# All fields gathered as 16 samples x 8 fields, 32x32 dots per sample, columns laid out by 32x64 copies, no engine loops

## The edit

A gather now fetches 8 fields of 16 samples, and four gathers make a block of 16 samples. Each gather is turned by itself, and ScalarE writes it into one buffer that holds the turned rows of all 512 samples, with the 32 fields of a sample next to each other. The dots are one 32x32 product for each sample and half of the 256 dimensions, in place of 64x64 products. Four blocks (64 samples) fill one PSUM bank; VectorE folds a bank at once, and a tile of one or two banks is laid out in z by 16 copies of 32x64 for each bank, eight on either engine. The tiles have 128, 128, 128, 64 and 64 samples, and the layers of a tile run in pieces during the blocks of the next. Slots for gathered rows go from 32 to 16. All loops are written out.

```diff
+SAMPLES = 512
+DIM = 256
+HALVES = DIM // P
+OCTET = 8
+OCTETS = FIELDS // OCTET
+BLOCK = P // OCTET
+BLOCKS = SAMPLES // BLOCK
+GATHERS = BLOCKS * OCTETS
+X_SLOTS = 16
+GROUP = P // FIELDS
+BLOCK_GROUPS = BLOCK // GROUP
+BANK_GROUPS = 16
+BANK_SAMPLES = BANK_GROUPS * GROUP
+BANK_BLOCKS = BANK_SAMPLES // BLOCK
+BANKS = SAMPLES // BANK_SAMPLES
 UPPER = FIELDS // 2
+QUADS = 4
 COLS = UPPER // QUADS
+TILE_BANKS = (2, 2, 2, 1, 1)
+TILES = len(TILE_BANKS)
+FIRST_BANK = tuple(sum(TILE_BANKS[:i]) for i in range(TILES))
...
-        x = sb("x", [P, TILE_GROUPS, dim])
-        xt = sb("xt", [P, XT_SLOTS, 2, halves, P])
...
+        x = sb("x", [P, X_SLOTS, DIM])
+        xt = sb("xt", [P, HALVES, SAMPLES, FIELDS])
         upper_sb = sb("upper_sb", [P, UPPER], I32)
+        merged = [sb(f"merged{i}", [P, BANK_GROUPS, UPPER]) for i in range(2)]
+        z = [sb(f"z{i}", [P, COLS, TILE]) for i in range(2)]
...
+        turned_ps = [ps(f"turned_ps{i}", [P, HALVES, 2 * P]) for i in range(2)]
+        dots_ps = [ps(f"dots_ps{i}", [P, BANK_GROUPS, FIELDS]) for i in range(2)]
+        wide_ps = [ps(f"wide_ps{i}", [P, 4, P]) for i in range(4)]
...
-            def gather_tile(t, first):
-                for k in range(TILE_GROUPS):
-                    if not first and k % 2 == 0:
-                        pool.wait_ge(turned, (t - 1) * TILE_PAIRS + k // 2 + 1)
-                        pool.nop(nofuse=True)
-                    if k % HALF_GROUPS == 0:
-                        pool.wait_ge(tile_rows_ready, t * 2 + k // HALF_GROUPS + 1)
-                        pool.nop(nofuse=True)
-                    landed = gathered[k // 2 if k < TILE_GROUPS - 2 else TILE_PAIRS - 1 + k % 2]
-                    nc.gpsimd.indirect_dma_start(
-                        x[:, k, :], None, tables,
-                        bass.IndirectOffsetOnAxis(tile_rows[:, k:k + 1], 0)).then_inc(landed, 16)
-            gather_tile(0, True)
-            with pool.Fori(1, n_tiles) as t:
-                gather_tile(t, False)
...
+            pool.wait_ge(rows_ready, 1)
+            for g in range(GATHERS):
+                if g >= X_SLOTS:
+                    pool.wait_ge(turned, g - X_SLOTS + 1)
+                nc.gpsimd.indirect_dma_start(
+                    x[:, g % X_SLOTS, :], None, tables,
+                    bass.IndirectOffsetOnAxis(rows_sb[:, g:g + 1], 0)).then_inc(gathered[g % X_SLOTS], 16)
...
+            def turn(g):
+                pe.wait_ge(gathered[g % X_SLOTS], (g // X_SLOTS + 1) * 16)
+                if g >= 2:
+                    pe.wait_ge(xt_ready, g - 1)
+                for h in range(HALVES):
+                    last_one = nc.tensor.transpose(turned_ps[g % 2][:, 0, h * P:(h + 1) * P],
+                                                   x[:, g % X_SLOTS, h * P:(h + 1) * P], ident[:, :])
+                last_one.then_inc(turned, 1)
+            def dots(b):
+                pe.wait_ge(xt_ready, OCTETS * (b + 1))
+                bank, at = divmod(b, BANK_BLOCKS)
+                if at == 0 and bank >= 2:
+                    pe.wait_ge(merged_ready, bank - 1)
+                for g in range(BLOCK_GROUPS):
+                    first = b * BLOCK + g * GROUP
+                    for h in range(HALVES):
+                        for s in range(GROUP):
+                            ins = xt[:, h, first + s, :]
+                            last_one = nc.tensor.matmul(
+                                dots_ps[bank % 2][s * FIELDS:(s + 1) * FIELDS, at * BLOCK_GROUPS + g, :],
+                                ins, ins, start=(h == 0), stop=(h == HALVES - 1))
+                last_one.then_inc(dots_done, 1)
...
-            def group_dots(p, q):
-                for h in range(halves):
-                    for u in range(2):
-                        part = slice(u * DUO, (u + 1) * DUO)
-                        rows = xt[:, p % XT_SLOTS, q, h, part]
-                        out = dots_ps[p // BATCH_PAIRS % 4][part, 2 * (p % BATCH_PAIRS) + q, :]
-                        last = nc.tensor.matmul(out, rows, rows, start=(h == 0), stop=(h == halves - 1))
-                return last
...
+            for t in range(TILES):
+                blocks = TILE_BANKS[t] * BANK_BLOCKS
+                for j in range(blocks):
+                    b = FIRST_BANK[t] * BANK_BLOCKS + j
+                    for o in range(OCTETS):
+                        turn(b * OCTETS + o)
+                    if t > 0 and j > 0:
+                        for piece in range((j - 1) * pieces // (blocks - 1), j * pieces // (blocks - 1)):
+                            layer(t - 1, piece)
+                    if b > 0:
+                        dots(b - 1)
+            dots(BLOCKS - 1)
+            for piece in range(pieces):
+                layer(last, piece)
...
+        pieces = [(s, q) for s in range(GROUP) for q in range(QUADS)]
+        by_dve, by_act = pieces[:8], pieces[8:]
+        def lay_out(engine_copy, t, share):
+            for k in range(TILE_BANKS[t]):
+                source = merged[(FIRST_BANK[t] + k) % 2]
+                zb = z[t % 2][:, :, k * BANK_SAMPLES:(k + 1) * BANK_SAMPLES].rearrange(
+                    "p c (g s) -> p s g c", s=GROUP)
+                for s, q in share:
+                    last_one = engine_copy(zb[q * FIELDS:(q + 1) * FIELDS, s, :, :],
+                                           source[s * FIELDS:(s + 1) * FIELDS, :, q * COLS:(q + 1) * COLS])
+            return last_one
...
-        blocks = [(s, q) for s in range(PER_GROUP) for q in range(QUADS)]
-        share_dve, share_act = blocks[:9], blocks[9:]
-        def lay_out(engine_copy, b, in_last, share):
-            start = (b * BATCH + HALF) % TILE
-            to = z_last if in_last and b >= BATCHES // 2 else z
-            zb = to[:, :, start:start + BATCH].rearrange("p c (g s) -> p s g c", s=PER_GROUP)
-            for s, q in share:
-                last = engine_copy(zb[q * FIELDS:(q + 1) * FIELDS, s, :, :],
-                                   merged[b % 2][s * FIELDS:(s + 1) * FIELDS, :, s % 2, q * COLS:(q + 1) * COLS])
-            return last
...
+            def copy_turned(g):
+                act.wait_ge(turned, g + 1)
+                b, o = divmod(g, OCTETS)
+                to = xt[:, :, b * BLOCK:(b + 1) * BLOCK, o * OCTET:(o + 1) * OCTET]
+                source = turned_ps[g % 2][:, 0, :].rearrange("p (h s f) -> p h s f", h=HALVES, f=OCTET)
+                nc.scalar.copy(to, source).then_inc(xt_ready, 1)
+            def lay_out_tile(t):
+                act.wait_ge(merged_ready, FIRST_BANK[t] + TILE_BANKS[t])
+                if t >= 2:
+                    act.wait_ge(l1_done, t - 1)
+                lay_out(nc.scalar.copy, t, by_act).then_inc(z_by_act, 1)
+            for t in range(TILES):
+                first = FIRST_BANK[t] * BANK_BLOCKS
+                for g in range(first * OCTETS, (first + TILE_BANKS[t] * BANK_BLOCKS) * OCTETS):
+                    copy_turned(g)
+                    if t > 0 and g == (first + 1) * OCTETS - 1:
+                        lay_out_tile(t - 1)
+            lay_out_tile(last)
...
+            def merge(k):
+                t = max(i for i in range(TILES) if FIRST_BANK[i] <= k)
+                dve.wait_ge(dots_done, (k + 1) * BANK_BLOCKS)
+                if k >= 2:
+                    before = max(i for i in range(TILES) if FIRST_BANK[i] <= k - 2)
+                    dve.wait_ge(z_by_act, before + 1)
+                    dve.wait_ge(z_by_dve, before + 1)
+                columns_of = dots_ps[k % 2]
+                nc.vector.stream_shuffle(merged[k % 2][:, :, :], columns_of[:, :, 0:UPPER], rotation).then_inc(shuffled, 1)
+                dve.wait_ge(shuffled, k + 1)
+                nc.vector.copy_predicated(merged[k % 2][:, :, :], upper_places,
+                                          columns_of[:, :, UPPER:]).then_inc(merged_ready, 1)
+            def lay_out_tile(t):
+                dve.wait_ge(merged_ready, FIRST_BANK[t] + TILE_BANKS[t])
+                if t >= 2:
+                    dve.wait_ge(l1_done, t - 1)
+                lay_out(nc.vector.tensor_copy, t, by_dve).then_inc(z_by_dve, 1)
...
+            for t in range(TILES):
+                if t > 0:
+                    relu1(t - 1)
+                if TILE_BANKS[t] == 2:
+                    merge(FIRST_BANK[t])
+                if t > 0:
+                    relu2(t - 1)
+                    store_y(t - 1)
+                merge(FIRST_BANK[t] + TILE_BANKS[t] - 1)
+                lay_out_tile(t)
+            relu1(last)
+            relu2(last)
+            store_y(last)
...
+    base = np.tile(base.reshape(OCTETS, OCTET).T, (BLOCK, 1))
+    rows = ids.reshape(BLOCKS, BLOCK, OCTETS, OCTET)
+    rows = rows.transpose(1, 3, 0, 2).reshape(P, GATHERS)
```

More of the change, by code:

```diff
@@ L135, in build, with tile_samples, tile_start, h1_out @@
         y_ready = sem("y_ready")
[L136 to L140, removed]
         y_stored = sem("y_stored")
         block = ctx.enter_context(nc.Block())
```

(171 more changed lines are left out.)

256 lines of the change are left out of this document (30 added, 226 removed).

## The program it belongs to

```python
e = jnp.stack([tbl_0[ids[:, 0]], ..., tbl_31[ids[:, 31]]], axis=1)   # (512, 32, 256)
iu, ju = jnp.triu_indices(32, k=1)
z = jnp.einsum('bnd,bmd->bnm', e, e)[:, iu, ju]                      # (512, 496)
h = jnp.concatenate([z, dense_ctx], axis=1)                          # (512, 512)
h = jnp.maximum(h @ W_top1 + b_top1, 0.0)                            # (512, 512)
h = jnp.maximum(h @ W_top2 + b_top2, 0.0)                            # (512, 256)
y = h @ W_top3                                                       # (512, 1)
```

## Baseline

| what | value |
|---|---|
| three timed runs, us | 178.29, 177.35, 183.14 (median 178.29) |
| span of the profiled execution, us | 181.6 |
| busy: TensorE / VectorE / ScalarE / GpSimd, us | 132.5 / 82.0 / 87.6 / 122.2 |
| matmul instructions of the dots | 1024, 48.8 us busy |
| copies to z on VectorE / ScalarE | 288 / 224 |
| mean granted TensorE clock | 0.906 |
| chain that ended last | GpSimd 32%, TensorE 29%, issue 15%, DMA 13%, VectorE 7% |

### One profiled run, no edit

The page is one execution under the profiler, slowest core; times in us unless marked ns, Lnnn a source line. Parts: engine busy times, 40 slices in busy tenths (PEclk is TensorE's granted clock), DMA queues, the critical chain, the costliest instruction groups (busy, mean ns, idle before and its releaser), DMA issues.

```text
span 181.6 us, 4622 instructions
## 1 busy us (share of the span) xinstructions
PE 132.5 (73%) x1636; PEld 106.6 (59%) x1636; DVE 82.0 (45%) x410; ACT 87.6 (48%) x296; POOL 122.2 (67%) x134
## 2 busy tenths in 40 slices
PE   0037868999629867898649658999529666799975
PEld 0035746778517645786527447889307545588775
DVE  1000856005981864007963663007973873204663
ACT  0015758223871957125584856116763954414640
POOL 2777777777777777777777777777777777771000
PEclk9999987999985999999987997899957999657999
DMA  4943433334434333333343333433334334331000
GB/s 117 336 118 97 117 99 105 114 95 116 107 100 116 98 107 112 96 114 108 101 116 95 107 109 93 116 104 98 114 95 113 110 92 117 100 106 58 4 0 4
DMA packets 7063, 18.72 MB, mean 103 GB/s; under 512 B 2532, under 2 KB 2660, under 8 KB 6919
## 3 DMA queue, kind: packets, MB, share of 16 engines
q0 software_dynamic: 6144, 16.79, 32.1%
q1 hardware_dynamic: 902, 1.73, 2.8%
HBM read 18.50 MB, written 0.00 MB: 102 GB/s over the span
## 4 chain that ended last, share of the span: by engine, by line
POOL 32%; PE 29%; issue 15%; DMA 13%; DVE 7%; ACT 2%; POOLq 1%; DVEq 0%; ACTq 0%
POOL x L180 32%; DMA x<-tables,tile_rows 12%; PE xt_ps L206 10%; PE dots_ps L228 8%; PE h_ps L263 7%; DVE z L356 3%; PE h_ps L256 2%; PE dots_ps L320 1%; DMA ids_sb<-ids 1%; DVE merged L428 1%; DVE z_last L356 1%; PE h_ps L282 1%; DVE merged L423 1%; ACT z_last L356 1%; ACT xt L387 1%
## 5 line engine op out<-in xcount | busy, mean ns | idle before, releaser
L180 POOL DMA_INDIRECT x<-tables,tile_rows x128 | 121.5, 949 | 41.2 <-issue 33.5
L206 PE MATMUL xt_ps<-ident,x 128*128 128x128 f32 x256 | 47.8, 316 | 32.9 <-DMA x<-tables,tile_rows 30.2
L387 ACT COPY xt<-xt_ps 128x512 f32<-128x512 f32 x63 | 36.5, 586 | 68.3 <-PE xt_ps L206 67.9
L206 PEld LDWEIGHTS xt_ps<-ident,x 128*128 128x128 f32 x256 | 30.8, 156 | 39.9 <-DMA x<-tables,tile_rows 21.9
L228 PE MATMUL dots_ps<-xt 128*64 128x64 f32 x1024 | 48.8, 245 | 4.3 <-ACT xt L387 3.5
L356 DVE COPY z<-merged 32x16 f32<-32x16 f32 x252 | 49.3, 196 | 4.0
L228 PEld LDWEIGHTS dots_ps<-xt 128*64 128x64 f32 x1024 | 39.7, 153 | 16.5 <-issue 7.8
L356 ACT COPY z<-merged 32x16 f32<-32x16 f32 x196 | 42.2, 215 | 5.1 <-DVE merged L428 2.5
L263 PE MATMUL h_ps<-z,w_sb 128*128 128x128 f32 x128 | 22.9, 312 | 0.7 <-ACT z L356 0.6
L423 DVE LOAD_MASK_SELECT merged<-dots_ps x32 | 0.3, 10 | 48.2 <-PE dots_ps L228 45.2
L263 PEld LDWEIGHTS h_ps<-z,w_sb 128*128 128x128 f32 x128 | 18.8, 214 | 3.0 <-DVE z L356 0.9
(11 more groups left out here) (35 smaller groups left out, 23.0 us busy)
## 6 DMA issues: line engine op xcount, KB each, us to landing
x<-tables,tile_rows POOLq DMA_INDIRECT x128, 2.8
w_sb<-w_slots SPq DMA_DIRECT2D x1, 1024.0 KB
w_sb<-w SPq DMA_DIRECT2D x1, 512.0 KB
ids_sb<-ids SPq DMA_DIRECT2D x1, 64.5 KB, 1.9
dense_sb<-dense SPq DMA_DIRECT2D x1, 38.2 KB
w_dense_sb<-w_dense SPq DMA_DIRECT2D x1, 34.0 KB
upper_sb<-upper SPq DMA_DIRECT2D x1, 8.0 KB, 1.8
b_sb<-b SPq DMA_DIRECT2D x1, 1.0 KB
```

The source lines that it names most:

```text
L180: nc.gpsimd.indirect_dma_start(x[:, k, :], None, tables, bass.IndirectOffsetOnAxis(tile_rows[:, k:k + 1], 0)).then_inc(landed, 16)
L206: last = nc.tensor.transpose(out[:, q, h, :], x[:, 2 * p + q, h * P:(h + 1) * P], ident[:, :])
L387: nc.scalar.copy(xt[:, p % XT_SLOTS, :, :, :], xt_ps[p % 2][:, :, :, :]).then_inc(xt_ready, 1)
```

## A guess before measuring

GpSimd's gathers set the floor and the tail decides: last turn 167.4, y copied at 181.7 against 179.9 before; 4.7 us regained goes on coarser last work, plus 1.8: 178.3 + 1.8 = 180.0 us, range 176.3 to 185.5.

## On the chip

The edit cost 8.2% of the run time.

The changed kernel is slower: 192.61 and 192.62 us, against 177.35 to 178.29 us before, a ratio of 1.0818 with an interval of 1.0753 to 1.0884. Now and then an execution of either kernel is some per cent longer, and the ratio leaves those out (here 197.4 and 197.5 us, and 183.1 before). The time lies above the predicted range.

A forecast was written before the change was run, and what follows sets the result against it.

The forecast's parts named there:

- The pace of GpSimd: Gathers on GpSimd: still 128, about 1.25 us from start to start, the last landing at about 167.0; this floor stays.
- The dots: TensorE's dot instructions: twice as many, half as wide, about 30 ns each; a block of 64 takes 1.9 us.
- The copies are off the path until the end: VectorE's and ScalarE's copies, 288 and 224 becoming 64 each, were claimed not to bound the time before the end.
- TensorE should just keep up: TensorE's 4.4 us of work fits the 5.0 us of four gathers, so the last rows turn at about 167.4.
- a risk near the end: Opposite risk: TensorE, with less slack, falls to half clock and comes three or more us late; no separate chance given.
- 4.7 us of lateness: Before the change, TensorE turned its last rows at 171.7, 4.7 us after landing; the change was to regain this.
- The end: After the last turn: older layers 2.2 us, dots 3.8, merge 1.2, copies 2.0, start 0.3, layers and y 4.8.

## Afterwards

### Why the prediction was wrong

The measured 192.6 us against the forecast 180.0 come from these steps.

**The main cause.** The changed kernel makes its copies to z for a whole tile at once, 16 copies in 4.97 us on ScalarE, and TensorE has to wait for them; it then works off its backlog at half clock, and its last layers run at half clock too. With seven of eight of these copies left out, on VectorE and ScalarE and for all tiles but the last, the kernel took 185.8 us in place of 192.6, so the bursts cost 6.8 of the 14.6 us lost. The half clock of the last layers is 2.8 more: 183.0 with TensorE's waits at the end filled as well with useless matmuls. Some 5 us remain to the 178.0 of before.

Most of the price of the bursts is the clock. With all copies made and only the end filled, the kernel took 191.5 us; with the waits at the bursts filled too, which keeps the bursts and gives TensorE more to do, it took 186.2; with the end filled and the copies left out, 183.0. So of 8.5 us, 5.3 come back with the clock and 3.2 are the hold-up itself.

**The pace of GpSimd** was right. The gathers kept their 949 ns and 0.3 between, and ended 0.8 us sooner than before. This floor stayed and did not bound the end.

**The dots** were sized at 30 ns each, 1.9 us for 64 of them. At full clock 64 took 0.76 us (12 ns each) and 1.08 at half clock; all 2048 took 30.7 us where the 1024 wider ones took 48.8. The Trainium skill, TensorE: Matmul & The Clock Gate, section on packing small matmuls, says that matmuls on different column strips of the array run concurrently; four samples stand side by side here, and the trace agrees. The error was on the safe side and hid the real one: TensorE had work to spare and was late all the same.

**"The copies are off the path until the end"** was the step that failed. Their sum did fall, from 512 copies to 128. But ScalarE also empties the turned rows, and there are only two PSUM buffers for them, each for one gather, where each of the two before held two. Before, it made 7 copies (1.6 us) at a time; now it makes 16 (4.97 us, the time of four gathers). No run tried larger buffers with the bursts in place, so what their halving adds stays open. I had summed the busy time and not asked how long the engine is away in one piece, nor what stands behind it in program order. TensorE's turns waited 5.1, 5.0, 4.9 and 3.6 us.

**"TensorE should just keep up", turning the last rows at 167.4**, followed from that and fell: it turned them at 173.6, 7 us after they landed. With most copies to z left out it did turn them at 166.1. At full clock the work for four gathers took 3.8 us (4.4 forecast) against the 5.0 in which they come, so there was slack; at half clock it took 4.8 (98.4 to 103.2) and next to nothing was caught up. I had named the half clock as a risk near the end (184 or above), and a row of the kernel before showed it (0.56 from 156 to 167), but I took that as a loss that the change would regain, and did not ask what half clock does to a backlog. The Trainium skill, on the same page, section on the oscillation of the clock, describes a kernel that waits for data between its bursts of matmuls and starts each burst at the lower clock. The traces agree: 0.50 from 138 to 146 behind the wait of 4.9 us, and 1.00 in 139 to 147 when that wait was filled. But they also have the clock at 0.50 ahead of this wait, from 130.7 on, where TensorE had only waited 0.7, 1.0 and 0.5 us for gathers; the filling brought it back up rather than kept it up.

**The mixing of two executions** hid some 5 us. The profiled execution of before was a long one (span 181.6, where the later runs that count have 175.2 to 177.1). I counted its 4.7 us of lateness as regained, and then added the difference to the typical 178.3. From my own terms, 14.3 us from last turn to y against 8.1 before, the sum on a typical run would have been about 178.3 + 6.2 = 184.5, an estimate from these rows, which takes it that a typical execution of before turned its last rows on time; no trace of one shows that. It would have forecast slower.

**The end** was sized at 14.3 us from the last turn to y. It took 15.6. Queued older layers and dots took about 4 (6.0 forecast), the fold 1.0 (1.2 forecast), the copies to z 2.5 (2.0 forecast; one on ScalarE takes 0.30 us, where 0.25 was forecast), and layers 1 to 3 took 8.1 where 4.8 were forecast: half clock behind the waits of 1.1 and 2.2 us. Held at full clock they took 5.7.

**What stays open.** Without bursts and with the clock held at the end, y is copied 13.3 us after the last turn, against 8.1 before. The trace puts these 5 us on older work queued behind the last turn, a fold and layout of 64 samples in one piece, and layers that start only when all of z is there. No run showed it by itself: folding and laying out the last samples 16 at a time, with the older work moved ahead, gave 186.2 us without the bursts (185.8 with the coarse end) and 193.8 with them (192.6), no gain in either. Spreading ScalarE's copies among those of turned rows, with layer 1 moved back, gave 191.0, and 191.8 with the older work also moved ahead; neither is clear of the noise. The waits for turned rows shrank there from 23.4 to 4.9 us, but the clock still fell to 0.50 and the last turn came at 174.6. A finer end with the clock held up was not tried.

### What to carry to other kernels

When copies are merged into fewer and larger ones, look at how long their engine is away in one piece and at the buffers that it should empty meanwhile; the sum of its busy time says nothing of that. Price a wait of TensorE with the work that follows it at half clock, and not with its own length alone. And before a difference read from a trace is added to a timed median, make sure that the traced execution is one of the median's kind.

### What the runs showed of the hardware

- Useless work made the kernel faster: some 12 matmuls of 128x128x128 at each of four waits and 21 shorter ones at the end took 192.6 us to 186.2.
- Behind waits of 1.1 and 2.2 us the last layers ran at half clock. Filled with 17-row matmuls, with waits of 0.5 and 1.1 us left over, they stayed at half clock (194.4 us in all); filled with 128-row matmuls, with 0.5 us left, they ran at full clock. Whether the rows or the leftover wait made the difference was not separated.
- Four 32-column dots side by side cost 12 ns each, so twice as many half-wide instructions took 30.7 us in place of 48.8.
- A copy of 32x64 float32 from SBUF to SBUF took 300 ns on ScalarE and 217 ns (median) on VectorE, where 32x16 took 215 and 173 (median): four times the elements for 1.4 and 1.3 times the time.
